# Moving the router's small product behind the next slot's transposes of probabilities

## The chip, the cores and the metric

The kernel runs on one core of a Trainium2 chip. The metric is the device time of one execution in microseconds. Its engines are TensorE (PE, with its weight loads shown apart as PEld), VectorE (DVE), ScalarE (ACT), GpSimd (POOL) and SyncE (SP), each working through its own queue in order and waiting on counters (semaphores) that the others raise.

## The reference

32 sequences (batches `b`) of 128 tokens, 128 wide, go through two layers. Four branches are added to the residual `x` one after the other:

```python
x = x + tanh(g_xattn[0]) * xattn0(layernorm(x), ctx_2048)   # 16 heads, 77 context rows and a null row, Wout, layernorm
x = x + tanh(g_ffn[0])   * ffn0(layernorm(x))               # 8-bit activations, ternary weights, conv of 3, silu
x = x + tanh(g_xattn[1]) * depool(layernorm(x), ctx_2048)   # scan over context rows, a row picked per token, W_in
x = x + tanh(g_ffn[1])   * moe(layernorm(x))                # 8 experts, top 2
# in moe:
gate_logits = xs @ Wg                                       # 128 -> 8 columns
weights, sel = top_k(gate_logits, 2); weights = softmax(weights)
out = sum of weights * (relu(xs @ W1[e] + b1[e]) @ W2[e] + b2[e]) over the two chosen experts
```

The change concerns `gate_logits`, the router's product.

## The kernel before, in words

The program is a software pipeline written out by hand. `program` walks over groups `g` of four batches; each batch `b` has four slots `q` = 0 to 3, and each engine has a function `slot(g, k, q, b, s)` that issues, in a fixed order, what that engine does in slot `s` = 4b + q. I call q = 0 to 3 the first to the fourth slot. In a slot several batches are at work, each at another stage: the scores of batch `b` (PE L808), the transposes of the probabilities of two slots ago (L816), the products with V of three slots ago (L836), the keys of the next group (`G`, L740 to L742 with `A_hi`), the convolution of batch b - 2 (L740 to L742 with `tap_hi`), the second half of the feed-forward of batch b - 3 (`w2q`, L862), and the router of batch b - 4. The order of everything is that of the code; there is no scheduler. `need` and `wait_ge` are waits for a counter, and what stands behind such a wait on an engine waits with it.

The router's path of batch b - 4: DVE normalises the rows into `xs` (first slot), PE transposes them into the PSUM bank `T2` (second slot, L822), ACT copies that to `xsT` (second slot, L1074, behind its exponentials and its copies of `attnT` and `V`), PE multiplies `xsT` with `w_gate` into eight columns of `T2` (L916, now at the end of the second slot), DVE takes the largest (L1459, MAX8) and their places (L1466) in the third slot, and after that PE may write `T2` again with the transpose of `h` (L934, end of the third slot).

Near it in the third slot: DVE ends its second slot with `xq`, the quantised rows of batch b - 2 (L1445). PE transposes `xq` (L826), ACT copies the result to `xqT_hi` (L1041), DVE takes the rest `xqT_lo` (L1454), and both go into the nine wide products of the convolution (L740 to L742, 512 columns). DVE's `xq` is at the end of a chain that begins in the second slot, behind the feed-forward update of the residual (L1424), which waits for PE's `w2_done`.

From slot 131 on, `tile_of` puts tiles of the experts' products (L756, L770) into the slots.

Of the kernel before, what the change touches and what calls it, by code (L numbers as in the profile page):

```python
# [23 lines left out]
def need(eng, sem, count):  # L24

    if isinstance(count, int) and count <= 0:
        return
    eng.wait_ge(sem, count)
# [15 lines left out]
def build(nc, a, out):  # L44
# [6 lines left out]
    E = a["L1_ffn_Wg"].shape[1]  # L51
# [34 lines left out]
    with ctx:  # L86
        def sb(name, shape, dtype=F32):
            return ctx.enter_context(nc.sbuf_tensor(name, shape, dtype))

        def sem(name):  # L90
            return ctx.enter_context(nc.semaphore(name))
# [14 lines left out]
        w_gate = sb("w_gate", [128, E])  # L106
# [56 lines left out]
        xsT = sb("xsT", [128, S])  # L163
# [104 lines left out]
        SC0, PT, SC1, YH, GC, VO, T1, T2 = bank  # L268
# [42 lines left out]
        m = {n: sem(n) for n in names}  # L311
# [3 lines left out]
        def valid(b, n=B):  # L315
            return not isinstance(b, int) or 0 <= b < n
# [345 lines left out]
        def ctx_bank(g, k):  # L662

            return (YH, VO, T1, T2)[k] if g == -2 else YH
# [6 lines left out]
        def _(pe):  # L671
# [116 lines left out]
            def slot(g, k, q, b, s):  # L788
# [13 lines left out]
                if valid(b):  # L802
                    need(pe, m["G_ready"], 16 * g + QH * (q + 1))
                    need(pe, m["hT_ready"], b + 1)
                    if s == 16:
# [4 lines left out]
                              start=True, stop=True).then_inc(m["s_done"], 1)  # L810
# [7 lines left out]
                if q == 1 and valid(b - 4):  # L818
                    need(pe, m["xs_ready"], b - 3)
                    need(pe, m["x4_ready"], b - 3)  # L820
                    need(pe, m["pos_taken"], b - 4)
                    pe.transpose(T2[:, 0:S], xs[:, k % 2, 0, 0:D], ident[:, :]).then_inc(m["T4_done"], 1)  # L822
                if q == 2 and valid(b - 2):
                    need(pe, m["xq_ready"], b - 1)
                    need(pe, m["x3_ready"], b - 2)
                    pe.transpose(T1[:, 0:S], xq[:, :], ident[:, :]).then_inc(m["xT_done"], 1)  # L826
# [70 lines left out]
                if q == 1:  # L897
                    if not isinstance(b, int) or 0 <= b + 8 < CT_LAST:
                        from_ = patch if 2 <= b + 8 < 4 else rows
                        if b + 8 < 2:  # L900
                            pe.wait_ge(ld_rows[k], 16)
                        elif b + 8 < 4:
                            pe.wait_ge(ld[f"rows{k}"], 16)
                        else:
                            pe.wait_ge(ld_rows[k % 2], 16 * ((b + 8) // 2))
                        need(pe, m["y_taken"], b - 1)
                        need(pe, m["hT_ready"], b + 1)
                        if g > -2:
                            need(pe, m["cThi_ready"], b + 8)
                            need(pe, m["cTlo_ready"], b + 8)  # L910
                        for c in range(CC):
                            mm = pe.transpose(ctx_bank(g, k)[:, J * c:J * c + J], from_[:, k % 2, 128 * c:128 * c + 128], ident[0:J, 0:J])
                        mm.then_inc(m["cT_done"], 1)
                    if valid(b - 4):
                        need(pe, m["xsT_ready"], b - 3)
                        pe.matmul(T2[:, 0:E], xsT[:, :], w_gate[:, :], start=True, stop=True).then_inc(m["gate_done"], 1)  # L916
                if q == 2:
                    if valid(b + 1):
                        need(pe, m["h1_ready"], b + 2)
# [17 lines left out]
                if q == 3 and valid(b - 1):  # L937
# [3 lines left out]
                    for i in range(INNER // 128):  # L941
                        mm = pe.matmul(YH[:, 0:D], attnT[:, (k + 1) % 2, i, :], w_out[:, i, :],  # L942
                                       start=(i == 0), stop=(i == INNER // 128 - 1))
                    mm.then_inc(m["y_done"], 1)

            program(pe, slot)

            for i in range(SLOT_STEPS, TILES + 2):
# [703 lines left out]
```

## Time and profile before

| what | us |
|---|---|
| median of 3 runs | 861.08 |
| the three runs | 856.96, 863.77, 861.08 |
| profiled execution | 860.79 |
| its span, first to last instruction | 858.3 |
| PE busy | 779.9 |
| DVE busy | 623.6 |
| ACT busy | 567.8 |
| POOL busy | 427.1 |

The profiled execution is one run; its span is what the trace covers. Busy times are of one engine, summed over the span. An idle time in brackets stands before an instruction, with the instruction on another engine that ended it.

### The profile page before, as it was taken

Reading aid. Unit: us, or ns where it says so; the run is one execution under the profiler, and the core shown is the slowest. Engines: PE = TensorE matmul, PEld = TensorE weight load, DVE = VectorE, ACT = ScalarE, POOL = GpSimd, SP = SyncE. Lnnn points to the kernel's source line nnn. Section 1 sums busy time; section 2 is a strip of 40 time slices with the busy share of each in tenths; the row PEclk is TensorE's granted clock in tenths of the full one; section 3 lists DMA queues with packets and bytes.
Section 4 is the critical chain, followed back from the end, with each engine's and each line's share of the span. In section 5 each row is a group of like instructions: output and inputs, shape, how many; then the busy total and the mean of one; then the engine's idle time right before and its main releaser. Section 6 shows DMA issues by size and latency. Waiting matters only on the chain.

```text
span 858.3 us, 22660 instructions
## 1 busy us (share of the span) xinstructions
PE 779.9 (91%) x6036; PEld 671.0 (78%) x6036; DVE 623.6 (73%) x2464; ACT 567.8 (66%) x2236; POOL 427.1 (50%) x881
## 2 busy tenths in 40 slices
PE   6899999999999999999999999998887798979982
PEld 6888888878788788888878878886665698979982
DVE  2845777877777777777777777788877676666567
ACT  4588776777777677677777767766565255646661
POOL 3022245555555455555655554555455455745542
PEclk9899999999999999999999999999798799999997
DMA  5401000000000000000000000021501011222265
GB/s 190 141 19 41 10 8 16 15 15 19 19 18 15 19 16 15 16 15 15 19 17 16 12 15 11 12 87 34 159 11 36 13 46 57 76 79 74 72 207 153
DMA packets 44324, 39.20 MB, mean 46 GB/s; under 512 B 10737, under 2 KB 38123, under 8 KB 44123
## 3 DMA queue, kind: packets, MB, share of 16 engines
q1 hardware_dynamic: 34792, 24.12, 9.9%
q0 software_dynamic: 4320, 8.89, 3.2%
q10 hardware_dynamic: 5088, 4.76, 1.7%
q8 instruction: 51, 0.84, 0.4%
q14 instruction: 73, 0.60, 0.2%
HBM read 25.69 MB, written 12.06 MB: 44 GB/s over the span
## 4 chain that ended last, share of the span: by engine, by line
PE 63%; DVE 11%; issue 9%; ACT 8%; POOL 5%; DMA 1%; DVEq 1%; ACTq 1%; POOLq 0%; SPq 0%
PE bank L740 10%; PE bank L836 7%; PE bank L741 7%; PE bank L808 7%; PE bank L742 7%; PE bank L816 5%; PE bank L756 4%; PE bank L770 4%; PE bank L942 4%; ACT probs L1050 3%; PE bank L916 1%; DVE ffn L1529 1%; ACT V L1069 1%; DVE qs L1530 1%; DVE x_res L1598 1%
## 5 line engine op out<-in xcount | busy, mean ns | idle before, releaser
L563 POOL TENSOR_SCALAR var_x<-mv_x 128x1 f32<-128x1 f32 x96 | 34.9, 364 | 264.7 <-DVE mv_x L1223 263.7
L1050 ACT ACTIVATE probs<-bank,neg_top 128x78 f32<-128x78 f32 x512 | 157.4, 322 | 5.3 <-DVE neg_top L1379 5.2
L1036 ACT ACTIVATE probsT<-bank 78x512 f32<-78x512 f32 x128 | 75.8, 592 | 118.0 <-PE bank L816 117.5
L1050 ACT ACTIVATION_READ_ACCUMULATOR probs<-bank,neg_top 128x1 f32 x512 | 104.9, 205 | 0.0
L570 POOL DMA_INDIRECT ye_d<-G,row_out x71 | 71.6, 1008 | 56.6 <-DVE G L1338 47.2
L808 PE MATMUL bank<-G,hT 128*128 128x312 f32 x256 | 94.3, 451 | 0.5 <-ACT G L1085 0.5
L1379 DVE TENSOR_REDUCE neg_top<-bank 128x4 f32<-128x312 f32 x128 | 59.9, 468 | 46.2 <-PE bank L808 44.8
L836 PE MATMUL bank<-probsT,V 78*64 78x128 f32 x1024 | 86.6, 291 | 2.9 <-ACT V L1069 2.3
L740 PE MATMUL bank<-ctxT_hi,A_lo 128*128 128x308 f32 x256 | 86.9, 340 | 1.2 <-DVE ctxT_lo L1448 1.2
L770 PE MATMUL bank<-G 128*128 128x128 f32 x568 | 77.0, 279 | 8.8 <-DVE G L1338 6.7
L816 PEld LDWEIGHTS bank<-ident,probs 128*78 128x78 f32 x512 | 58.7, 120 | 30.3 <-DVE probs L1390 2.9
L1015 ACT ACTIVATE G<-bank,w_now 128x128 f32<-128x128 f32 x284 | 80.8, 377 | 1.1 <-PE bank L756 1.1
L756 PE MATMUL bank<-xtT,w_now 128*128 128x128 f32 x568 | 78.1, 282 | 3.3 <-ACT G L1015 2.5
L816 PE MATMUL bank<-ident,probs 128*78 128x128 f32 x512 | 78.3, 276 | 1.1 <-DVE probs L1390 0.9
L742 PE MATMUL bank<-ctxT_hi,A_hi 128*128 128x308 f32 x256 | 79.0, 309 | 0.0
L770 PEld LDWEIGHTS bank<-G 128*128 128x128 f32 x568 | 69.9, 194 | 11.6 <-issue 11.6
L741 PE MATMUL bank<-ctxT_lo,A_hi 128*128 128x308 f32 x256 | 78.7, 307 | 0.0
L628 POOL DMA_INDIRECT xe_d<-xs,row_now x64 | 70.4, 1100 | 13.9 <-issue 11.0
L836 PEld LDWEIGHTS bank<-probsT,V 78*64 78x64 f32 x1024 | 55.0, 139 | 26.5 <-issue 26.2
L756 PEld LDWEIGHTS bank<-xtT,w_now 128*128 128x128 f32 x568 | 70.7, 196 | 4.7 <-issue 3.2
L1390 DVE TENSOR_TENSOR probs<-probs,rden 128x312 f32<-128x312 f32 x128 | 62.0, 485 | 4.4
L740 PE MATMUL bank<-wv_hi,ctxv_lo 128*128 128x256 f32 x192 | 64.2, 334 | 0.7 <-ACT V L1069 0.6
(266 smaller groups left out, 2185.1 us busy)
## 6 DMA issues: line engine op xcount, KB each, us to landing
xt<-xe_d SPq DMA_DIRECT2D x71, 64.5 KB, 1.8
patch<-ctx SPq DMA_DIRECT2D x34, 77.0 KB
rows<-ctx SPq DMA_DIRECT2D x30, 77.0 KB
G<-L_ffn_W SPq DMA_DIRECT2D x1, 2048.0 KB, 8.2
out<-x_res SPq DMA_DIRECT2D x8, 256.0 KB, 2.3
wv_lo<-ye_d ACTq DMA_DIRECT2D x3, 512.0 KB, 5.6
ye_d<-G,row_out POOLq DMA_INDIRECT x71, 2.3
G<-L_xattn_Wkv SPq DMA_DIRECT2D x1, 1024.0 KB, 6.0
```

The source lines that it names most:

```text
L570: pool.indirect_dma_start(ye_d, bass.IndirectOffsetOnAxis(ap=row_out[:, i % 8, :], axis=0), ye[:, i % 4, :], None)\
L740: pe.matmul(o, w_lo, x_hi, start=first, stop=False)
L741: pe.matmul(o, w_hi, x_lo, start=False, stop=False)
L742: return pe.matmul(o, w_hi, x_hi, start=False, stop=last)
L756: mm = pe.matmul(H_BANK[j % 2][:, 128 * c:128 * c + 128], w1_now[:, j % 4, 128 * c:128 * c + 128], xtT[:, j % 2, :], start=True, stop=True)
L770: mm = pe.matmul(Y_BANK[j % 2][:, 0:D], hbT[:, (j + 2) % 4, c, :], w2_now[:, (j + 2) % 4, c, :], start=(c == 0), stop=(c == FFC - 1))
L808: pe.matmul(SC[s % 2][:, 0:QH * JN], hT[:, k % 2, :], G[:, g % 2, k, QH * q:QH * q + QH, :].rearrange("p h j -> p (h j)"), start=True, sto ...
L816: mm = pe.transpose(PT[0:JN, 128 * i:128 * i + 128], probs[:, t % 3, i, :], ident[:, :])
L836: mm = pe.matmul(AT[half_of:half_of + DH, S * (i // 2):S * (i // 2) + S], V[:, vb, QH * qt + i, :], probsT[:, t % 2, i, :], start=True, st ...
L1015: ins = act.activation(hbT[:, (j + 3) % 4, c, :], H_BANK[(j + 1) % 2][:, 128 * c:128 * c + 128], ACT.Relu, bias=w1_now[:, (j + 3) % 4, FF ...
L1036: act.activation(probsT[:, t % 2, :, :].rearrange("p h s -> p (h s)"), PT[0:JN, :], ACT.Copy)\
L1050: ins = act.activation(probs[:, s % 3, i, :], SC[s % 2][:, JN * i:JN * i + JN], ACT.Exp, bias=neg_top[:, s % 2, i:i + 1], accum_out=den[:, ...
```

## The change

One `if` with its wait and its matrix product is taken from the end of PE's second slot and put into the third slot, behind the transposes of probabilities and ahead of the transpose of `xq`. The counters, the number of instructions and the batch that is worked on stay.

```diff
--- before.py
+++ after.py
@@ -820,6 +820,9 @@
                     need(pe, m["x4_ready"], b - 3)
                     need(pe, m["pos_taken"], b - 4)
                     pe.transpose(T2[:, 0:S], xs[:, k % 2, 0, 0:D], ident[:, :]).then_inc(m["T4_done"], 1)
+                if q == 2 and valid(b - 4):
+                    need(pe, m["xsT_ready"], b - 3)
+                    pe.matmul(T2[:, 0:E], xsT[:, :], w_gate[:, :], start=True, stop=True).then_inc(m["gate_done"], 1)
                 if q == 2 and valid(b - 2):
                     need(pe, m["xq_ready"], b - 1)
                     need(pe, m["x3_ready"], b - 2)
@@ -911,9 +914,6 @@
                         for c in range(CC):
                             mm = pe.transpose(ctx_bank(g, k)[:, J * c:J * c + J], from_[:, k % 2, 128 * c:128 * c + 128], ident[0:J, 0:J])
                         mm.then_inc(m["cT_done"], 1)
-                    if valid(b - 4):
-                        need(pe, m["xsT_ready"], b - 3)
-                        pe.matmul(T2[:, 0:E], xsT[:, :], w_gate[:, :], start=True, stop=True).then_inc(m["gate_done"], 1)
                 if q == 2:
                     if valid(b + 1):
                         need(pe, m["h1_ready"], b + 2)
```

PE's queue at the turn from the second to the third slot, in the middle of the run, before. The names in brackets are the counters that the instruction waits for; `T2`, `SC` and the other PSUM banks are all printed as `bank`.

```order
L912 MATMUL bank<-ident,rows 128x77 [waits cThi_ready,hT_ready,cTlo_ready,y_taken,loaded_rows0]
L912 MATMUL bank<-ident,rows 128x77
L916 MATMUL bank<-w_gate,xsT 128x8 [waits xsT_ready]
L808 MATMUL bank<-G,hT 128x312 [waits exp_ready,hT_ready,G_ready]
L816 MATMUL bank<-ident,probs 78x128 [waits pT_ready,norm_ready]
L816 MATMUL bank<-ident,probs 78x128 x3
L826 MATMUL bank<-ident,xq 128x128 [waits x3_ready,xq_ready]
L836 MATMUL bank<-probsT,V 64x128 [waits oT_ready,V_ready,pT_ready]
```

And the same place now:

```order
L915 MATMUL bank<-ident,rows 128x77 [waits cThi_ready,hT_ready,cTlo_ready,y_taken,loaded_rows0]
L915 MATMUL bank<-ident,rows 128x77
L808 MATMUL bank<-G,hT 128x312 [waits exp_ready,hT_ready,G_ready]
L816 MATMUL bank<-ident,probs 78x128 [waits pT_ready,norm_ready]
L816 MATMUL bank<-ident,probs 78x128 x3
L825 MATMUL bank<-w_gate,xsT 128x8 [waits xsT_ready]
L829 MATMUL bank<-ident,xq 128x128 [waits x3_ready,xq_ready]
L839 MATMUL bank<-probsT,V 64x128 [waits oT_ready,V_ready,pT_ready]
```

The product with `w_gate` has moved past the scores (L808) and the four transposes of `probs` (L816), and stands directly ahead of the transpose of `xq`.

A later place on PE, where no keys and context rows are prepared any more, before:

```order
L862 MATMUL bank<-w2q,q3T 128x128 [waits qT_ready]
L862 MATMUL bank<-w2q,q3T 128x128 x3
L916 MATMUL bank<-w_gate,xsT 128x8 [waits xsT_ready]
L808 MATMUL bank<-G,hT 128x312 [waits exp_ready,hT_ready,G_ready]
L816 MATMUL bank<-ident,probs 78x128 [waits pT_ready,norm_ready]
L816 MATMUL bank<-ident,probs 78x128 x3
L826 MATMUL bank<-ident,xq 128x128 [waits x3_ready,xq_ready]
L836 MATMUL bank<-probsT,V 64x128 [waits oT_ready,V_ready,pT_ready]
```

and now:

```order
L865 MATMUL bank<-w2q,q3T 128x128 [waits qT_ready]
L865 MATMUL bank<-w2q,q3T 128x128 x3
L808 MATMUL bank<-G,hT 128x312 [waits exp_ready,hT_ready,G_ready]
L816 MATMUL bank<-ident,probs 78x128 [waits pT_ready,norm_ready]
L816 MATMUL bank<-ident,probs 78x128 x3
L825 MATMUL bank<-w_gate,xsT 128x8 [waits xsT_ready]
L829 MATMUL bank<-ident,xq 128x128 [waits x3_ready,xq_ready]
L839 MATMUL bank<-probsT,V 64x128 [waits oT_ready,V_ready,pT_ready]
```

Here too it moved past the scores and the four transposes.

DVE's queue from the end of the second slot into the third, which is the same before and now:

```order
L1445 TENSOR_SCALAR xq<-z,qs 128x128 [waits c_h2]
L1448 TENSOR_TENSOR ctxT_lo<-bank,ctxT_hi 128x2x77 [waits cThi_ready]
L1379 TENSOR_REDUCE neg_top<-bank 128x4 [waits s_done]
L1387 RECIPROCAL rden<-den 128x4 [waits exp_ready]
L1390 TENSOR_TENSOR probs<-probs,rden 128x312 [waits c_norm]
L1454 TENSOR_TENSOR xqT_lo<-bank,xqT_hi 128x128 [waits xThi_ready]
L1459 MAX best<-bank 128x8 [waits gate_done,main_ready]
```

The first row belongs to the second slot. The MAX8 that reads the product stands behind the rest `xqT_lo`, as before.

## Rows read from the trace of the kernel before

**Rows 1.** The page's first part, busy time of each engine over the span.

```profile
PE 779.9 (91%) x6036; PEld 671.0 (78%) x6036; DVE 623.6 (73%) x2464; ACT 567.8 (66%) x2236; POOL 427.1 (50%) x881
```

**Rows 2.** By stretch: PE, PEld, DVE, ACT, POOL busy; clock, DMA share, GB/s.

```profile
117.00:568.00 451.00, 432.88 (x3380) 362.86 (x3379) 351.65 (x1454) 329.87 (x1335) 251.22 (x551) 1.00 0.05 16
...
568.00:690.00 122.00, 102.77 (x699) 81.02 (x698) 93.27 (x384) 68.07 (x271) 60.86 (x127) 0.85 0.22 61
```

**Rows 3.** Who waited for whom over the run: us, times, longest.

```profile
PE bank L916 <- ACT xsT L1074: 25.4, 29, 2.3
...
PEld bank L916 <- ACT xsT L1074: 30.4, 29, 2.4
...
ACT probsT L1036 <- PE bank L816: 117.5, 90, 2.8
```

**Rows 4.** Groups, 117 to 568 us: busy us, mean ns, idle before.

```profile
L916 PE MATMUL bank<-w_gate,xsT 128*128 128x8 f32 x48 | 9.3, 267 | 18.1 <-ACT xsT L1074 18.1
...
L1445 DVE TENSOR_SCALAR xq<-z,qs 128x128 f32<-128x128 f32 x24 | 10.4, 434 | 0.8
...
L1424 DVE SCALAR_TENSOR_TENSOR x_res<-bank,back,x_res 128x128 f32<-128x128 f32 x23 | 8.1, 351 | 15.1 <-PE bank L862 15.1
```

**Rows 5.** Timeline of one batch: start us, us, engine line op, [idle before].

```profile
449.01 0.30 PE L912 MATMUL bank<-ident,rows 77*128 77x77 f32 x2
...
449.71 0.28 ACT L1074 ACTIVATE xsT<-bank 128x128 f32<-128x128 f32 x1
...
450.04 0.39 PE L916 MATMUL bank<-w_gate,xsT 128*128 128x8 f32 x2 [0.74 <-ACT xsT L1074]
...
450.44 0.29 DVE L1445 TENSOR_SCALAR xq<-z,qs 128x128 f32<-128x128 f32 x1
...
450.89 0.60 PE L816 MATMUL bank<-ident,probs 128*78 128x128 f32 x4
...
451.10 0.48 DVE L1379 TENSOR_REDUCE neg_top<-bank 128x4 f32<-128x312 f32 x1
...
451.33 0.27 PE L826 MATMUL bank<-ident,xq 128*128 128x128 f32 x1
...
451.54 0.66 PE L836 MATMUL bank<-probsT,V 78*64 78x128 f32 x8
...
452.32 0.29 DVE L1454 TENSOR_TENSOR xqT_lo<-bank,xqT_hi 128x128 fp32r<-128x128 f32 x1
...
452.53 0.17 DVE L1459 MAX8 best<-bank 128x8 f32<-128x8 f32 x1
...
453.10 0.48 PE L740 MATMUL bank<-tap_hi,xqT_lo 128*128 128x512 f32 x1
```

**Rows 6.** Timeline, the last batch of the stretch: POOL and DVE.

```profile
567.26 1.10 POOL L628 DMA_INDIRECT xe_d<-xs,row_now  x1 [0.17 <-issue]
...
567.80 0.60 DVE L1445 TENSOR_SCALAR xq<-z,qs 128x128 f32<-128x128 f32 x1
```

**Rows 7.** Timeline, a batch in which PE waits for `xq` at full clock.

```profile
694.61 0.28 DVE L1445 TENSOR_SCALAR xq<-z,qs 128x128 f32<-128x128 f32 x1
...
694.95 0.33 PE L826 MATMUL bank<-ident,xq 128*128 128x128 f32 x1 [0.27 <-DVE xq L1445]
...
695.12 0.62 PE L756 MATMUL bank<-xtT,w_now 128*128 128x128 f32 x4
```

**Rows 8.** Timeline, the first batch of the tail.

```profile
586.44 0.42 PE L916 MATMUL bank<-w_gate,xsT 128*128 128x8 f32 x2 [1.67 <-ACT xsT L1074]
...
587.00 0.56 DVE L1445 TENSOR_SCALAR xq<-z,qs 128x128 f32<-128x128 f32 x1
...
589.09 1.12 PE L836 MATMUL bank<-probsT,V 78*64 78x128 f32 x8
```

**Rows 9.** Timeline, the batch of 665 us: PE waits for `xq` at half clock.

```profile
668.74 0.47 PE L826 MATMUL bank<-ident,xq 128*128 128x128 f32 x1 [3.11 <-DVE xq L1445]
...
669.14 1.12 PE L836 MATMUL bank<-probsT,V 78*64 78x128 f32 x8
```

## The prediction

> **What bounds the kernel now.** I read the busy table first: TensorE is busy 779.9 of 858.3 us [rows 1]. By stretch [rows 2]: from 117 to 568 us, 24 batches in full swing, PE is busy 432.88 of 451.00 us, idle 18.1 us, at a granted clock of 1.00. From 568 to 690, where the last batches run with less beside them, it is busy 102.77 of 122 at a mean clock of 0.85. Next, who waits for whom [rows 3]: over the whole run PE waits 25.4 us, 29 times, for the copy `xsT` on ACT before the router's product (L916), its weight load 30.4 us. In the stretch of 24 batches those waits are 18.1 us [rows 4], which is all the idle time PE has there. So the wait to be attacked is real, and stands on the engine that sets the pace. What is open is what ends last once it is gone.
>
> For that I read one batch in order of time [rows 5]. The transposes of context rows (L912) end at 449.01 + 0.30 = 449.31; the product starts at 450.04, right after `xsT` ended at 449.99: idle 0.74. Then come the third slot's scores and the four transposes of probabilities (L816, 450.89 to 451.49), the transpose of `xq` (L826) at 451.33 and the products with V (L836) at 451.54. DVE finished `xq` at 450.44 + 0.29 = 450.73. The batches repeat this every 19.53 us (first product of the stretch at 117.95, the 24th at 567.23, over 23).
>
> **The change, part by part.** It removes nothing and adds nothing: 32 batches, two passes each of L916. On the other four engines the order is unchanged. What moves is PE's one wait, past five instructions (scores, four transposes), behind none of which `xsT` is used.
>
> *The wait for `xsT`* goes, at 0.72 to 0.87 us in each of the 24 batches. I call the old start of the product zero. PE then reaches the transposes' end, with the product behind them, near 0.3 to 0.5, when `xsT` (at -0.05) has long landed. The product's own issue time stands behind L816 instead of ahead of the scores, still ahead of L826, so PE arrives at L826 at 1.29 - 0.73 = 0.56. The product itself is costed at nothing new: it takes the same place in PE's sum.
>
> *What is late next is `xq`.* It ends at 0.69 in this batch, and 0.66 (the first) to 1.17 (the last) over the 24; their mean is 0.89. That is a start near 0.45 and a mean duration of 434 ns [rows 4]. DVE's work before it starts from PE's own w2 product in the second slot: L1424 waits 15.1 us for it over 23 batches [rows 4], some 0.65 each, so `xq` keeps its distance from PE's second slot, whatever is gained elsewhere. It will not come sooner. At an arrival of 0.56 PE waits in every batch. After such a wait the transpose starts 0.05 after the end of `xq` and its successor 0.17 later [rows 7] (694.61 + 0.28, 694.95, 695.12); covered, it was 0.21 [rows 5]. I take 0.25 for both together: L836 starts at X + 0.25, where X is the end of `xq`, instead of 1.50. The gain of a batch is 1.25 - X: 0.56 in the batch shown, 0.08 at the worst, 0.36 in the mean. Over 24 batches 24 x 1.25 - 21.3 = **8.7 us**, period 19.17 instead of 19.53.
>
> *Why X varies:* the shortest `xq` took 0.285 us, the mean 0.434 [rows 4]; that of 567.80 took 0.60, and lies beside the issue of an indirect DMA on POOL (567.26 to 568.36), with the two ending together within 0.04 [rows 6]. In the batch shown first that DMA ended at 450.10, before `xq` began. Where POOL stands in the second slot does not depend on PE's third, so I keep the mix. By Trainium Architecture — The Big Picture of the Trainium skill (section What this means for kernel authors), VectorE and GpSimd share a port pair by an exclusive lock; the trace agrees in that stretched 0.60, and the lock would make X late in each batch if the two always met.
>
> *Is the gain given back later in the batch?* The widest product of the slot needs `xqT_lo`, ending at 2.57 (452.32 + 0.29) and used at 3.06 [rows 5]. Ahead of it on DVE stands the maximum of the scores (L1379, at 1.06), which can start when DVE is through its second slot, at best 0.1 earlier. So `xqT_lo` ends between 2.45 and 2.57, and PE arrives at 3.06 - 0.36 = 2.70. It is covered by 0.1 to 0.25 us; if that cover went, the gain of a batch would be bounded by 3.06 - 2.57 - 0.05 = 0.44, more than the mean gain. DVE reads the product (MAX8) at 2.49 [rows 5], the product now ends near 0.7: nobody waits for the moved work. ACT waits for the transposes of probabilities 117.5 us, 90 times [rows 3]; an earlier transpose is an earlier start for ACT, and it has room. So each batch hands on what it gained.
>
> *The tail.* Four more products are waited for after 568 (at 586.44, 608.26, 629.16, 648.27; idle 1.67, 1.25, 1.76, 2.27). At the first L836 starts at 2.65 and `xq` ends at 1.12 [rows 8]. There PE ran at half clock, and a waited transpose at that clock holds its successor for 0.40 [rows 9], so L836 would start at 1.12 + 0.05 + 0.40 = 1.57: 1.08 gained. The two like it (X 1.20 and 1.22, L836 at 2.83) give 1.18 and 1.16, the one at full clock (X 0.83) 0.42: **3.8 us**. Nothing if POOL's or DVE's chain, on which these batches partly hang, absorbs it. The batch of 665 already waited 3.11 us for `xq` [rows 9] and gains nothing of its own. The last three products waited for nothing, and cost nothing where they go.
>
> **Sum**, against the profiled execution (860.79, of which 858.3 is the span): 860.8 - 8.7 - 3.8 = **848.3 us**. The median of the three runs is 861.08, 0.3 higher. The bounds of the term that decides: X at 0.66 in all 24 would give 24 x 0.59 = 14.2, with the tail 842.8; X at 1.17 would give 1.9, without the tail 858.9. I take the mean of the 24, as POOL's work is unchanged. This case alone reaches from 843 to 856.
>
> **Rivals.**
>
> *Full recovery (0.08).* If something I do not see brings `xq` forward, all 25.4 us go: 860.8 - 25.4 = 835.4. For it: the idle time is wholly the wait for `xsT`. Against it: X was never below 0.66, against an arrival of 0.56. Where `xq` were early, the weight load would count as well. TensorE: Matmul & The Clock Gate of the Trainium skill (Part 2, What happens when you issue a matmul) has weight loads pulled ahead of matmuls still in flight; the trace agrees, since L826 follows its load when covered and starts with it when waited for, and by the 30.4 us of the load's wait the sum would be 830.4.
>
> *Gain mostly absorbed (0.30).* Either the port meets `xq` in each batch, X = 1.17 and 1.9 us in 24 batches, with the tail 855.1; or DVE, which hardly moves forward with PE in the third slot, is late with `xqT_lo` by another 0.3. The time is about 856, no change by measurement. For it: those margins are 0.1 to 0.25. Against: DVE waits for PE in the second slot of each batch, so nothing accumulates.
>
> *Slower, by the clock (0.05).* The idle time moves from before the scores to before the transpose of `xq`. In full swing it shrinks from 0.73 to some 0.35, at a clock of 1.00, so nothing should fall. In the tail it is still over a microsecond, and there the clock is at 1.2 GHz part of the time: mean 0.85 over 122 us [rows 2]. Were a few more microseconds of it at half clock and its mean 0.74, the stretch would take 122 x 0.85 / 0.74 = 140 us, 18 more; less the 8.7 gained before it that is 870. It decides from a mean of 0.79 down, where the loss equals the 8.7. The same page of the Trainium skill, in its Part 1, has the clock throttled by default and released by activity; by that the mended idle time could only help, and the tail's mean would rise.
>
> *The change does not do what it says (0.02).* If `xsT` were still awaited at the new place, the wait would only move: 861. The product arrives near 0.3, `xsT` is there at -0.05; it would have to slip by 0.35, and nothing ahead of it on ACT moved.
>
> **How the numbers follow.** The likeliest case has 0.55, the rest as given. This kernel's three runs lie within 0.8%, so about 1% is what can be told from no change: 852.5 is the line. The likeliest case lies under it for four fifths, 0.44; with the full recovery and some of the absorbed case's better edge that is 0.56 faster. Same: the rest of the likeliest, nearly all of the absorbed one and the unmoved wait, 0.40. Slower: 0.04. The range takes the likeliest case's edges, widened to 841 below, for a part of the recovery, and to 858 above.
>
> **What would show it.** In the changed profile PE should wait for `xq` before the transpose of L829, about 0.35 us in each batch of full swing, and hardly for `xsT`; the period should be 19.1 to 19.3; L816 should come about 1.0 earlier behind L912, and the clock should stay 1.00 up to the last batches. If instead PE waits before the wide products for `xqT_lo`, DVE has taken the pace. If the period is below 19, `xq` came earlier than I allow. If the period is as said and the time is not, the tail undid it.

## The result, and the profile after

| | us |
|---|---|
| before, median of 4 runs | 862.42 |
| changed, median of 4 runs (846.16 to 851.07) | 848.46 |
| ratio to before, 95% interval | 0.9854 (0.9822 to 0.9887) |
| the changed kernel again, beside other kernels, 6 runs | 848.36, ratio 0.9869 (0.9846 to 0.9891) |
| profiled execution of the changed kernel | 846.16, span 843.4 |

The ratio is taken over the single executions; it is not the quotient of the two medians, which would be 0.984. The forecast was 848.3. The kernel is faster by 1.3 to 1.5%. Whether the 12.5 us came from where they were expected is another question, for which I read the same views again. First who waits for whom, over the whole run (us, times, longest):

```profile
ACT probsT L1036 <- PE bank L816: 83.3, 62, 2.2
...
PEld bank L829 <- DVE xq L1445: 22.3, 30, 3.4
...
PE bank L829 <- DVE xq L1445: 19.4, 30, 3.3
```

The wait for `xsT` before the router's product, 25.4 us in [rows 3], is down to 3.7 us in 5 waits, and the transpose of `xq`, which waited three times before (3.8 us), waits 30 times. The groups of 117 to 560 us (busy, mean ns, idle before) answer to [rows 4]:

```profile
L829 PE MATMUL bank<-ident,xq 128*128 128x128 f32 x24 | 7.9, 329 | 13.0 <-DVE xq L1445 13.0
...
L825 PE MATMUL bank<-w_gate,xsT 128*128 128x8 f32 x46 | 7.0, 225 | 0.0
...
L1445 DVE TENSOR_SCALAR xq<-z,qs 128x128 f32<-128x128 f32 x23 | 10.2, 441 | 0.8
...
L1424 DVE SCALAR_TENSOR_TENSOR x_res<-bank,back,x_res 128x128 f32<-128x128 f32 x23 | 8.1, 351 | 15.2 <-PE bank L865 15.2
```

The product (L825) waits for nothing in full swing; DVE's `xq` takes 441 ns in the mean of the 23 in this window (434 over 24 before), and DVE waits for PE's w2 product 15.2 us as it did (15.1). PE now waits 13.0 us for `xq`. One batch in order of time, the same one as in [rows 5]:

```profile
442.31 0.30 PE L915 MATMUL bank<-ident,rows 77*128 77x77 f32 x2
...
442.45 0.73 PE L808 MATMUL bank<-G,hT 128*128 128x312 f32 x2
...
443.02 0.28 ACT L1074 ACTIVATE xsT<-bank 128x128 f32<-128x128 f32 x1
...
443.34 0.30 PEld L825 LDWEIGHTS bank<-w_gate,xsT 128*128 128x128 f32 x2
...
443.45 0.29 PE L825 MATMUL bank<-w_gate,xsT 128*128 128x8 f32 x2
...
443.72 0.29 DVE L1445 TENSOR_SCALAR xq<-z,qs 128x128 f32<-128x128 f32 x1
...
444.06 0.33 PE L829 MATMUL bank<-ident,xq 128*128 128x128 f32 x1 [0.33 <-DVE xq L1445]
...
444.32 0.66 PE L839 MATMUL bank<-probsT,V 78*64 78x128 f32 x8
...
445.14 0.28 DVE L1454 TENSOR_TENSOR xqT_lo<-bank,xqT_hi 128x128 fp32r<-128x128 f32 x1
...
445.88 0.48 PE L740 MATMUL bank<-tap_hi,xqT_lo 128*128 128x512 f32 x1
```

The scores (L808) start 0.14 after the transposes of context rows, not 1.28 after them (450.29 against 449.01). `xsT` is there at 443.30, the product's weight load at 443.34 and the product at 443.45: the load lies under the matmul ahead of it, as before the change it did not. Then PE stands still until `xq` ends at 444.01.

The same can be read from all 24 batches, cutting each period at the first wide product of the convolution, the end of PE's w2 product and the end of `xq` (means of 24, from the timelines):

| stretch of one period | before | changed |
|---|---|---|
| wide product to the end of w2 | 14.68 | 14.69 |
| end of w2 to the end of `xq` | 2.67 | 2.66 |
| end of `xq` to the next wide product | 2.18 | 1.89 |
| period | 19.53 | 19.24 |

The distance from w2 to `xq` did not change. All of the 0.29 us gained in a batch lies between the end of `xq` and the wide product.

### Where the time went, by stretch

The whole time mixes parts that the change cannot touch. I cut the trace at the first wide product of the convolution (L740 with `xqT_lo`) in three batches: the second one, the 26th and the last. Between the first two marks lie the 24 products that were waited for in full swing, between the 26th and the last the tail. In the changed kernel the first two marks are

```profile
99.84 0.48 PE L740 MATMUL bank<-tap_hi,xqT_lo 128*128 128x512 f32 x1
...
561.61 0.48 PE L740 MATMUL bank<-tap_hi,xqT_lo 128*128 128x512 f32 x1
```

that is 461.77 us; before they were at 101.58 and 570.28, 468.70 us. Over all kernels of this study (one profile each, from the timelines; "rest" goes up to the end of the last row of the timeline, in all of them 2.3 us ahead of the span's end):

| kernel | first mark | 24 batches | tail | rest |
|---|---|---|---|---|
| before | 101.58 | 468.70 | 126.66 | 159.04 |
| changed | 99.84 | 461.77 | 123.38 | 156.11 |
| changed, again | 101.48 | 461.76 | 123.46 | 159.02 |
| e1_middle_only | 101.62 | 461.95 | 126.68 | 159.96 |
| e2_tail_only | 101.47 | 468.79 | 123.25 | 158.88 |
| e3_copy_first | 101.34 | 461.81 | 122.85 | 159.10 |
| e8_gate_behind_scores | 98.41 | 461.67 | 125.41 | 155.77 |
| e5_before_xq_early | 99.09 | 468.76 | 126.63 | 158.44 |
| e4_after_xq_early | 99.35 | 458.21 | 127.35 | 157.96 |
| e6_scatter_third | 101.35 | 458.24 | 123.34 | 156.03 |
| e9_early_and_lo | 101.03 | 455.08 | 123.37 | 159.00 |
| e7_xq_behind_V | 98.66 | 449.97 | 125.19 | 158.75 |
| e10_all_three | 99.34 | 455.17 | 124.75 | 159.66 |
| e11_behind_V_scatter_third | 99.37 | 449.50 | 125.65 | 158.41 |

The 24 batches repeat within 0.3 us between kernels that should be alike there. The start varies by 3 us and the rest by 4 us, without regard to the kernel: the same program had 99.84 and 156.11 in one execution, 101.48 and 159.02 in another. The change is worth 6.9 us in the 24 batches and 3.3 in the tail, 10.2 together. The span of the profiled execution is 14.9 shorter than that of before (843.4 against 858.3); the other 4.7 us belong to start and rest.

### The profile page after: what moved, and what is told of

Same layout as the page of the kernel before. It is cut to its first block, busy times and chain, and to the rows that moved or that the text cites. A ratio compares the mean times of both kernels' runs of the same rounds, so it can differ in the third digit from the quotient of the medians.

```text
span 843.4 us, 22660 instructions
## 1 busy us (share of the span) xinstructions
PE 768.3 (91%) x6036; PEld 662.9 (79%) x6036; DVE 616.7 (73%) x2464; ACT 568.6 (67%) x2236; POOL 426.8 (51%) x881
## 4 chain that ended last, share of the span: by engine, by line
PE 74%; DVE 15%; issue 5%; POOL 2%; ACT 2%; DMA 1%; DVEq 1%; ACTq 1%; SPq 0%; POOLq 0%
PE bank L740 12%; PE bank L741 9%; PE bank L742 9%; PE bank L839 8%; PE bank L808 6%; PE bank L942 6%; PE bank L756 6%; PE bank L770 6%; PE bank L816 5%; DVE xq L1445 2%; DVE z L1444 1%; DVE raw_x L1218 1%; PE bank L829 1%; DVE x_res L1598 1%; DVE qs L1441 1%
## 5 line engine op out<-in xcount | busy, mean ns | idle before, releaser
L808 PE MATMUL bank<-G,hT 128*128 128x312 f32 x256 | 92.0, 441 | 0.5 <-ACT G L1085 0.5
L740 PE MATMUL bank<-ctxT_hi,A_lo 128*128 128x308 f32 x256 | 86.9, 339 | 1.3 <-DVE ctxT_lo L1448 1.3
L839 PE MATMUL bank<-probsT,V 78*64 78x128 f32 x1024 | 84.7, 286 | 2.9 <-ACT V L1069 2.3
L816 PEld LDWEIGHTS bank<-ident,probs 128*78 128x78 f32 x512 | 57.7, 118 | 30.7 <-DVE probs L1390 4.4
L756 PE MATMUL bank<-xtT,w_now 128*128 128x128 f32 x568 | 76.4, 278 | 3.8 <-ACT G L1015 2.9
L816 PE MATMUL bank<-ident,probs 128*78 128x128 f32 x512 | 77.0, 273 | 1.6 <-DVE probs L1390 1.4
L756 PEld LDWEIGHTS bank<-xtT,w_now 128*128 128x128 f32 x568 | 69.0, 192 | 5.2 <-issue 3.9
L1390 DVE TENSOR_TENSOR probs<-probs,rden 128x312 f32<-128x312 f32 x128 | 62.0, 484 | 4.4
L740 PE MATMUL bank<-wv_hi,ctxv_lo 128*128 128x256 f32 x192 | 63.8, 332 | 0.7 <-ACT V L1069 0.6
```

Source lines behind the costliest of these rows:

```text
L740: pe.matmul(o, w_lo, x_hi, start=first, stop=False)
L756: mm = pe.matmul(H_BANK[j % 2][:, 128 * c:128 * c + 128], w1_now[:, j % 4, 128 * c:128 * c + 128], xtT[:, j % 2, :], start=True, stop=True)
L808: pe.matmul(SC[s % 2][:, 0:QH * JN], hT[:, k % 2, :], G[:, g % 2, k, QH * q:QH * q + QH, :].rearrange("p h j -> p (h j)"), start=True, sto ...
L816: mm = pe.transpose(PT[0:JN, 128 * i:128 * i + 128], probs[:, t % 3, i, :], ident[:, :])
L839: mm = pe.matmul(AT[half_of:half_of + DH, S * (i // 2):S * (i // 2) + S], V[:, vb, QH * qt + i, :], probsT[:, t % 2, i, :], start=True, st ...
```

## The experiments

**One part alone.** In `e1_middle_only` the product moves in the batches with b under 28, in `e2_tail_only` in those from 28 on. In the cuts of code from here on, `...` stands for lines left out, and the comments are mine.

```diff
-                    if valid(b - 4):                        # second slot
+                    if valid(b - 4) and b >= B - GB:
...
+                if q == 2 and valid(b - 4) and b < B - GB:  # third slot (e2: the two conditions exchanged)
```

> The product is moved in the batches of full swing alone (b under 28, 24 products that are waited for); in the tail it stays in the second slot. Theory A: convolution to convolution over the 24 batches takes 461.8 us as in the changed kernel (468.7 before), and the whole is about 7 us faster than before, ratio 0.992. Theory F (the tail's mended clock is the larger part): under 4 us faster, ratio 0.996.

Measured: 854.11 us, ratio 0.9912 (0.9885 to 0.9939); 24 batches 461.95, tail 126.68 as before.

> The product is moved in the tail alone (b from 28 on), where 4 products are waited for. Theory A: the stretch of 24 batches stays at 468.7 us, the tail gives 3 to 4 us, ratio 0.996. Theory F: 6 us or more, ratio 0.993 or less, with a higher granted clock there.

Measured: 856.61 us, ratio 0.9952 (0.9929 to 0.9976); 24 batches 468.79, tail 123.25. The parts add up: 0.88% and 0.48% make 1.36%, against 1.46% and 1.31% for the changed kernel. The middle is the larger part, as theory A has it. In the tail its 3 to 4 us came (3.4), but with the higher clock of theory F: these are its busy times and the granted clock from 568 to 690 us, to be held against 0.85 in [rows 2]:

```profile
568.00:690.00 122.00, 101.06 (x733) 79.78 (x732) 94.20 (x391) 70.46 (x279) 62.20 (x129) 0.92 0.23 62
```

**The same wait taken away without moving the product.** ACT copies `xsT` ahead of `attnT` and `V`:

```diff
+                if q == 1 and valid(b - 4):                 # ACT, ahead of the copies to attnT and V
...
+                    act.activation(xsT[:, :], T2[:, 0:S], ACT.Copy).then_inc(m["xsT_ready"], 1)
...
-                if q == 1 and valid(b - 4):                 # ACT, behind them
...
```

> The product stays at the end of the second slot, but ACT copies xsT ahead of attnT and V instead of behind them, about 1.1 us sooner, so that it has landed when PE comes. Theory A (the wait for xsT was the cost, and xq is what ends last once it is gone): PE waits 0 for xsT and about 0.5 us a batch for xq, the time is that of the changed kernel, ratio 0.985 of before, 848 to 850. Theory B (the place matters: the product between other matmuls hides its own weight load): 2 to 4 us slower than the changed kernel, ratio 0.989.

Measured: 849.60 us, ratio 0.9886 (0.9864 to 0.9908). The ratio alone cannot tell A from B: its interval holds B's 0.989, lies just above A's 0.985 (though the time is within A's 848 to 850), and overlaps that of the changed kernel. The stretch can: 461.81 us for the 24 batches against 461.76 and 461.77. There the place of the product is worth nothing, the wait is all. PE's wait for `xq` is there too, from 117 to 560 us:

```profile
PE bank L826 <- DVE xq L1445: 10.1, 23, 0.6
```

**A little of the wait put back.** The product goes ahead of the transposes of probabilities:

```diff
+                if q == 2 and valid(b - 4):                 # PE, behind the scores (L808)
...
-                if q == 2 and valid(b - 4):                 # PE, behind the transposes (L816)
```

> The product goes only behind the scores of the third slot, ahead of the four transposes of probabilities. PE then comes to it about 0.6 us sooner than in the changed kernel and may wait some tenths for xsT. Theory A (xq ends last): those tenths are inside the wait for xq, which shrinks by as much; ratio 0.985, the sum of both waits as in the changed kernel. Theory C (each tenth of PE's idle time before the product counts by itself): 24 x 0.2 = 5 us slower than the changed kernel, ratio 0.991.

Measured: 850.00 us, ratio 0.9891 (0.9874 to 0.9909); 24 batches 461.67. From 117 to 560 us:

```profile
PEld bank L813 <- ACT xsT L1074: 15.9, 23, 0.8
...
PEld bank L829 <- DVE xq L1445: 7.5, 19, 0.6
PE bank L813 <- ACT xsT L1074: 4.5, 23, 0.4
PE bank L829 <- DVE xq L1445: 2.4, 12, 0.4
```

PE waits for `xsT` again in 23 batches, and the stretch is no longer: these tenths lie inside the time in which `xq` is not there anyway. Theory C falls, by the stretch; the ratio alone, 0.989, is nearer to its 0.991 than to A's 0.985. What also fell is A's sum: PE's two waits are 6.9 us, not the 13.0 of the changed kernel, at the same length, while the weight loads' are 23.4 (15.9 there). Idle time in the matmul rows is no measure of what is lost; how far apart two marks stand is. In the tail this kernel gains only 1.3 us, which accounts for much of its distance from the changed kernel.

**Making what is late next earlier.** DVE computes `xq` ahead of the statistics and moments of batch b - 3, once in the changed kernel and once in the kernel before:

```diff
-                    if valid(b - 3):
-                        stats(b - 3, x_res[:, b - 3, :], raw3, raw_sem[3], m["x3_ready"])
...
-                    if valid(b - 3):
-                        moments(b - 3, raw3, mv3, raw_sem[3], m["st3"])
...
                         dve.tensor_scalar(xq[:, :], z2[:, :], ...).then_inc(m["xq_ready"], 1)
+                    if valid(b - 3):
+                        stats(...)
+                    if valid(b - 3):
+                        moments(...)
```

> The kernel before with the same move of DVE's statistics behind xq, the product at its old place. Theory A: xq was covered by the wait for xsT, so the time is that of before within 1 us, ratio 1.000, and the wait for xsT stays at 0.73 us a batch. Theory E (the move of the statistics is worth something by itself, DVE's order being the cost): as much faster than before as the run above is faster than the changed kernel.

Measured: 859.31 us, ratio 1.0005 (0.9991 to 1.0020); 24 batches 468.76. Where `xsT` is waited for, an earlier `xq` is worth nothing: the wait is 26.7 us, 29 times, and theory E falls.

> The changed kernel, and DVE makes xq ahead of the statistics and moments of batch b-3 in its second slot, about 0.35 us sooner. Theory A: PE's wait for xq falls from 0.53 to about 0.2 us a batch, 24 x 0.35 = 8 us faster than the changed kernel, about 840, ratio 0.975. Theory D (xqT_lo or ACT is as close behind as xq): no more than 2 us faster, PE waits before the wide products instead.

Measured: 847.54 us, ratio 0.9861 (0.9839 to 0.9883); 24 batches 458.21. That is 3.6 us less than the changed kernel, so `xq` did bind, but less than half of the 8 forecast. Its timeline shows what is late next:

```profile
326.18 0.28 DVE L1441 TENSOR_SCALAR xq<-z,qs 128x128 f32<-128x128 f32 x1
...
326.52 0.33 PE L829 MATMUL bank<-ident,xq 128*128 128x128 f32 x1
...
327.66 0.48 DVE L1390 TENSOR_TENSOR probs<-probs,rden 128x312 f32<-128x312 f32 x1
...
328.06 0.28 DVE L1454 TENSOR_TENSOR xqT_lo<-bank,xqT_hi 128x128 fp32r<-128x128 f32 x1
...
328.50 0.47 PE L740 MATMUL bank<-tap_hi,xqT_lo 128*128 128x512 f32 x1
```

The transpose still follows the end of `xq` by 0.06, as in all 24 batches, though here no idle time is shown before it. `xq` ends 0.29 sooner after w2 than in the changed kernel (means of 24: 2.37 for 2.66), half by its earlier start and half because it is never stretched now, with 0.29 the mean duration for 0.435. That would be 7.0 us. But the wide product starts 0.16 after `xqT_lo` ends (328.34), and 1.98 after the transpose instead of 1.83: DVE, which got the statistics back behind `xq`, is late with `xqT_lo`. This is theory D's mechanism, at a larger gain in the stretch than the 2 us that D allowed. In the whole time little of it is left, as the tail took back what was won (127.35 for 123.38).

**The port between DVE and POOL.** POOL issues a batch's second indirect DMA in the third slot instead of the second:

```diff
-                if q < 2 and valid(b - 5):
+                if q in (0, 2) and valid(b - 5):
...
```

> The changed kernel, and POOL issues the second indirect DMA of a batch in the third slot instead of the second, so that none lies beside xq. Theory A with the port (POOL's issue stretches xq from 0.29 to 0.60 us): all xq take 0.29, PE's wait for xq and the period shrink by 0.15 us in the mean, 24 x 0.15 = 3.5 us faster in the stretch of 24 batches (458.3 instead of 461.8); the stretched instruction may turn up in the third slot, where h has slack. Rival (the stretch has another cause, such as xq waiting for its own operands): durations of xq stay as they are.

Measured: 842.54 us, ratio 0.9778 (0.9752 to 0.9805); 24 batches 458.24, to 0.1 us the expected number. In the changed kernel POOL's issue lies beside `xq`:

```profile
308.42 1.10 POOL L628 DMA_INDIRECT xe_d<-xs,row_now  x1 [0.17 <-issue]
...
308.95 0.59 DVE L1445 TENSOR_SCALAR xq<-z,qs 128x128 f32<-128x128 f32 x1
...
309.60 0.33 PE L829 MATMUL bank<-ident,xq 128*128 128x128 f32 x1 [0.64 <-DVE xq L1445]
```

and in this one it does not:

```profile
309.09 0.28 DVE L1445 TENSOR_SCALAR xq<-z,qs 128x128 f32<-128x128 f32 x1
...
309.43 0.33 PE L829 MATMUL bank<-ident,xq 128*128 128x128 f32 x1 [0.32 <-DVE xq L1445]
...
311.46 1.11 POOL L628 DMA_INDIRECT xe_d<-xs,row_now  x1 [0.61 <-issue]
```

In the changed kernel 11 of the 24 `xq` take over 0.45 us, in this one none (117 to 560 us):

```profile
L1445 DVE TENSOR_SCALAR xq<-z,qs 128x128 f32<-128x128 f32 x24 | 6.9, 286 | 0.9
```

In the whole time this kernel is 0.8 to 0.9% under the changed one, about twice what the stretch gives. The tail is as it was (123.34), so the remainder lies in start and rest, and no experiment explains it.

**Giving PE other work while `xq` is made.** The transpose of `xq` goes behind the products with V:

```diff
-                if q == 2 and valid(b - 2):                 # PE, ahead of the products with V
-                    need(pe, m["xq_ready"], b - 1)
...
+                if q == 2 and valid(b - 2):                 # PE, behind them
+                    need(pe, m["xq_ready"], b - 1)
...
```

> The changed kernel, and PE transposes xq behind the products with V of the third slot instead of ahead of them, 0.6 us of other work later. Theory A: PE comes to the transpose at about 1.0 to 1.1 (from the old start of the product) and xq is there at 0.94 in the mean, so the wait nearly goes and the 24 batches gain up to 0.4 us each, 8 us, 453 to 455 us for the stretch, unless xqT_lo becomes late, which it does from about 0.3 us later than now: then 457. Theory G (a wait on PE only moves with its place): stretch at 461.8 us.

Measured: 837.05 us, ratio 0.9732 (0.9699 to 0.9764); 24 batches 449.97, more than theory A allowed by 3 us. Its busy times from 117 to 550 us are

```profile
117.00:550.00 433.00, 430.81 (x3381) 361.92 (x3380) 344.99 (x1447) 331.06 (x1339) 251.71 (x551) 1.00 0.05 16
```

By these, PE is idle 2.2 of 433 us. I had taken 1.0 to 1.1 as PE's arrival and the old distance to the wide products; here the transpose starts right at the end of the longest `xq` (321.93 + 0.60, 322.58) and what used to stand between it and the wide products, the products with V, is already done. Theory G falls.

The 2.2 us are not all that PE loses there. The same batch goes on:

```profile
323.35 0.29 DVE L1454 TENSOR_TENSOR xqT_lo<-bank,xqT_hi 128x128 fp32r<-128x128 f32 x1
...
323.61 0.27 PE L923 MATMUL bank<-ident,h 128*128 128x128 f32 x1
...
323.79 0.47 PE L740 MATMUL bank<-tap_hi,xqT_lo 128*128 128x512 f32 x1
```

In all 24 batches the wide product starts 0.14 to 0.15 after the end of `xqT_lo`, the distance that `e4` showed where `xqT_lo` was late. It starts 0.26 after the transpose ahead of it (L923) in the mean, where it starts 0.03 after it in the changed kernel. That is 0.23 a batch or 5.6 us in the stretch, of which the rows show 1.2 as idle time. So `xqT_lo` is what ends last in `e7_xq_behind_V`.

**The three edits together, and two.** `e9_early_and_lo` has `xq` ahead of the statistics and `xqT_lo` ahead of the reciprocal on DVE; `e10_all_three` also the transpose behind the products with V.

> The changed kernel with xq ahead of the statistics on DVE, and xqT_lo ahead of the reciprocal and the normalisation of probabilities in the third slot. xq early alone gave 458.2 us for the 24 batches, with the wide products starting 0.15 after xqT_lo, that is bound by it. Theory A: with xqT_lo 0.6 us earlier that bound goes, PE keeps a wait for xq of 0.1 to 0.5, and the 24 batches take 454 to 456 us, ratio 0.980. Theory H (DVE's or ACT's sum of work is the pace by now): 458 us.

Measured: 842.42 us, ratio 0.9803 (0.9778 to 0.9828); 24 batches 455.08, within A's 454 to 456. The bound by `xqT_lo` is gone: the wide product follows L923 by 0.03 again.

> The same, and PE transposes xq behind the products with V. Theory A: no wait is left on PE in full swing; the period is PE's own work, 19.53 less the weight load's wait of 0.9, the 24 batches take 447 to 450 us, ratio 0.973. Theory H: another wait of PE takes its place and the stretch stays above 454 us.

Measured: 843.61 us, ratio 0.9808 (0.9786 to 0.9830); 24 batches 455.17. Theory A is wrong here and H right: slower than `e7_xq_behind_V` with fewer edits. One batch:

```profile
309.64 0.19 POOL L613 TENSOR_TENSOR rstd_x<-var_x,ratio 128x1 f32<-128x1 f32 x1
309.87 0.34 DVE L1226 TENSOR_SCALAR h<-x_res,mv_x,rstd_x 128x128 f32<-128x128 f32 x1 [1.34 <-POOL rstd_x L613]
...
310.21 0.16 DVE L1466 FIND_INDEX8 best_at<-best,bank 128x8 uint32<-128x8 f32 x1
...
310.51 0.30 PE L934 MATMUL bank<-ident,h 128*128 128x128 f32 x1 [0.19 <-DVE best_at L1466]
```

The statistics that were put behind `xq` feed POOL's chain. DVE stands 1.34 us before `h`, with the places of the largest queued behind it, and the transpose of `h` (L934) at the end of the slot waits. From 117 to 550 us L934 waits 4.3 us and its weight load 13.6; in `e7_xq_behind_V` and in `e9_early_and_lo` the load waits 0.3 and L934 itself not at all. So neither the order on DVE nor the one on PE costs this alone, only both together. No run has the transpose behind the products with V and one of the two moves on DVE, so that it is the statistics that cost is read from this chain and not shown.

The last kernel joins the two edits that helped, the transpose behind the products with V and the scatter in the third slot.

> The transpose of xq behind the products with V (450.0 us for the 24 batches, 837 in all), and besides POOL's second indirect DMA in the third slot. Theory A: PE has next to no idle time left in full swing (430.8 of 433 us busy), so an earlier xq is worth at most 2 us there; only the tail, where idle time is left, could give more. 835 to 837, ratio 0.973. Rival: the port still costs PE 0.15 us a batch, 833.

Measured: 836.64 us, ratio 0.9726 (0.9699 to 0.9752); 24 batches 449.50. No different from `e7_xq_behind_V` (0.9732). The expectation gave PE's lack of idle time as the reason, and the timeline shows another. `xq` is 0.15 shorter, but `xqT_lo` waits on DVE behind the normalised probabilities (L1390) and is late as before: the wide product starts 0.15 after its end in all 24 batches and now 0.33 after L923, 0.30 later than in the changed kernel, 7.2 us in the stretch. An edit that brings `xqT_lo` alone forward on top of `e7_xq_behind_V` was not run. Both kernels beat the changed one by 1.2 to 1.5%, and `e7_xq_behind_V` does it with four lines moved.

The changed kernel itself was run again beside the last ones.

> The changed kernel once more, beside the two kernels below on the same chip. Theory A: ratio 0.985 to 0.989, 461.8 us for the 24 batches; what differs between its profiles is the start, up to the first transposes of xq at 78 to 81 us, and the end.

Measured: 848.36 us, ratio 0.9869 (0.9846 to 0.9891); 24 batches 461.76.

## Why the prediction was right, and where it was not

- *The wait for `xsT` goes, and with it all of PE's idle time in full swing is open.* Right in full swing: L825 waits 0 there. Not in the tail: at each of the four products PE still waits at the new place, 0.57 to 1.35 us where it was 1.25 to 2.27, the longest so (timeline of the changed kernel):

```profile
600.82 0.39 PE L825 MATMUL bank<-w_gate,xsT 128*128 128x8 f32 x2 [1.35 <-ACT xsT L1074]
```

  In the tail ACT is further behind than the five instructions last. At the second of them the wait is even longer than it was (1.35 for 1.25). The prediction had only asked whether `xq` was there; what it gave 0.02 for the whole, that `xsT` is still awaited at the new place, is what happened in these four.
- *`xq` is late next and keeps its distance from w2.* Right: the table by stretch of the period shows it, and `e4`, `e5` and `e6` from three more sides. An earlier `xq` is worth 3.6 or 3.5 us after the change and 0.0 before it.
- *A waited transpose holds its successor until X + 0.25.* Too small, and the term of the sum that missed. It starts 0.05 after `xq` ends, but its successor 0.26 later (444.06, 444.32), not 0.20, and that delay stays: from its start to the wide products it is 1.83 (before 1.77). So a batch gains 3.06 - 0.05 - 1.83 = 1.18 less X, not 1.25 less X: 24 x 1.18 - 21.3 = 7.0 us, with 6.9 measured, for 8.7. The 0.17 of [rows 7] was between a transpose and a product of another kind; the V products come later.
- *PE waits about 0.35 us for `xq` in each batch.* It was 0.54 (13.0 over 24). PE comes some 0.16 earlier than 0.56, as the weight load of the product, waited for before, now lies under the transposes: in the batch shown L816 starts 0.70 after the transposes of context rows for 1.88 before, 1.18 sooner where about 1.0 was expected. Since `xq` is awaited this changed nothing in the sum.
- *Nothing is given back in the slot.* Right: `xqT_lo` ends 1.36 after the transpose's start and is used at 1.83. The time between end and use fell to 0.15 where `xqT_lo` was late (`e4` and `e7`) and under 0.14 in no batch of any run, so the true cover was 0.32.
- *The tail gives 3.8 us.* It gave 3.3, but not where it was expected, so the near agreement is luck. From mark to mark the six batches of the tail gain 0.2, -0.2, -1.0, 2.6, -0.3 and 2.0 us, where 1.1, 1.2, 0.4, 1.2, 0 and 0 were forecast (`e2_tail_only` repeats the measured ones within 0.1). Two things were missing in the working: the `xsT` wait that stayed, and the clock. The largest loss and the largest gain go with the granted clock: the third batch lost 1.0 us with a mean clock of 0.88 for 0.94 before, the fourth gained 2.6 with 1.00 for 0.84. The prediction kept half clock at the first of the four products. There, in the batch of [rows 8], the two passes of the scores took 1.39 us (at 586.71), and they take 0.74 now (at 575.93); at the second product it is the same, 1.39 (608.70) and 0.74 (598.07). The mean granted clock is 0.92 for 0.85. The Trainium skill's TensorE: Matmul & The Clock Gate (Part 1) has activity release the throttle; the trace agrees in direction, PE's idle time before the scores being gone and the clock higher there. How much of the 3.3 us is clock and how much is wait, no run separates.
- *The period is 19.17.* It is (559.77 - 116.94) / 23 = 19.25 from transpose to transpose, by the 0.07 above.
- *Full recovery*, given 0.08: not by this change, and for the reason given. `e7` shows that it was one further move away: 449.97 is 18.7 under 468.70, as much as the 18.1 of [rows 4] and a little of the weight loads. That too was not the end, as PE is still held by `xqT_lo` there.
- *The port.* The prediction drew on Trainium Architecture — The Big Picture of the Trainium skill (What this means for kernel authors) for the exclusive lock of VectorE and GpSimd. `e6` shows what it costs here: 0.15 us a batch in the mean of `xq`, 3.5 us in 24 batches, and all of it counts once `xq` is what PE waits for.
- *The sum.* 8.7 + 3.8 = 12.5 stood against 6.9 + 3.3 = 10.2 in the stretches. The medians came out 848.46 and 848.36, as near as 0.2 us to 848.3; but the ratios' intervals are 4 to 6 us wide, and start and rest move by 3 to 4 us from one execution to the next. In the first comparison the medians fell by 14.0, in the later one by 11.1 (859.42 to 848.36), for 12.5 forecast. The agreement in the whole is closer than the working deserved; in full swing the mechanism was right and its size a quarter too large, in the tail only the total came near.

Not settled: what makes the rest 156 us in some executions and 159 in others. In the shorter one the granted clock was 1.00 from 804 to 824 us, in the other 0.91 in the matching stretch. That is not shown to be the cause, and in the kernel before, with a rest of 159, it was 1.00 from 816 to 836 us.

## What to carry to other kernels

When a wait on the busiest engine is to be removed, list the next operand that the same engine needs and when it is ready: the gain ends there (here 6.9 of 18.1 us), and it says which neighbour to move next (another 11.8 us by putting the products with V ahead of the transpose). Measure such a change between two marks inside the repeating part; there 0.3 us could be told, over the whole run hardly 2. Do not take PE's idle time for what is left to win: look at how far apart its instructions start, and at a constant short distance from the end of an operand. Before moving work behind the late operand on its producer, follow who else is fed by it: `e10_all_three`, with statistics put behind `xq`, is 5.2 us slower in the stretch than `e7_xq_behind_V` without them.

## What was unexpected of the hardware

- A transpose whose operand was waited for holds the next matmul for 0.26 us where the same pair takes 0.20 to 0.21 when covered; small, but with the rounding in the working 1.8 us of an expected 8.7.
- A 128x128 f32 VectorE instruction of 0.29 us took 0.59 to 0.60 beside a GpSimd indirect DMA issue of 1.10 us, and ended with it. Moving that issue elsewhere, with no other edit, gave 3.5 us in 24 batches.
- Idle time shown before matmuls fell from 13.0 to 6.9 us (`e8_gate_behind_scores`) with the distance of the marks unchanged. In `e7_xq_behind_V` the wide products started 5.6 us late in sum, and 1.2 of that was shown as idle time.
